# Three experts' inputs by 0-1 products instead of two, three of four relus on ScalarE, and a token copy moved into a wait

**Profile.** The page is one execution under the profiler, slowest core; times in us unless marked ns, Lnnn a source line. Parts: engine busy times, 40 slices in busy tenths (PEclk is TensorE's granted clock), DMA queues, the critical chain, the costliest instruction groups (busy, mean ns, idle before and its releaser), DMA issues. The chain is left out here.

```text
span 883.8 us, 17604 instructions
## 1 busy us (share of the span) xinstructions
PE 862.1 (98%) x5571; PEld 687.3 (78%) x5571; DVE 668.4 (76%) x2061; ACT 711.6 (81%) x1978; POOL 534.1 (60%) x796
## 2 busy tenths in 40 slices
PE   8999999999999999999999999999999999999994
PEld 7777877778877778777777777787777787767894
DVE  5878777777878687877778687977777777855884
ACT  5888888888888888888988888888888888873451
POOL 3655566576566755676566665676566656663454
PEclk9999999999999999999999999999999999999998
DMA  7000980000000000000000000000000000005960
GB/s 289 2 1 2 260 195 13 13 19 19 13 13 2 36 1 13 13 19 18 13 13 15 13 13 13 1 21 1 14 13 12 11 13 13 2 28 181 305 207 23
DMA packets 25197, 41.29 MB, mean 47 GB/s; under 512 B 3302, under 2 KB 17239, under 8 KB 24720
## 3 DMA queue, kind: packets, MB, share of 16 engines
q1 hardware_dynamic: 21456, 33.47, 12.5%
q0 software_dynamic: 3072, 5.94, 1.9%
q10 hardware_dynamic: 576, 0.75, 0.3%
HBM read 25.80 MB, written 16.82 MB: 48 GB/s over the span
## 5 line engine op out<-in xcount | busy, mean ns | idle before, releaser
L454 POOL TENSOR_SCALAR prob<-prob,rsum 128x128 f32<-128x128 f32 (+3 forms) x512 | 265.0, 538 | 220.1 <-DVE rsum L1242 214.3
L619 ACT ACTIVATE prob<-srow,nmax 128x512 f32<-128x512 f32 (+3 forms) x512 | 286.6, 561 | 64.4 <-DVE nmax L1230 61.2
L1230 DVE CUSTOM_DVE_ANT_0 srow<-bank,consts 128x512 f32<-128x512 f32 (+3 forms) x512 | 247.2, 488 | 85.8 <-issue 63.7
L876 PE MATMUL bank<-consts,prob 128*128 128x128 f32 x1280 | 201.9, 273 | 0.2 <-POOL prob L454 0.2
L876 PEld LDWEIGHTS bank<-consts,prob 128*128 128x128 f32 x1280 | 158.4, 141 | 22.8 <-POOL prob L454 0.5
L447 POOL TENSOR_TENSOR qlo<-qx,qhi 128x384 fp32r<-128x384 f32 x128 | 129.4, 1011 | 48.5 <-ACT qhi L584 47.3
L628 ACT ACTIVATE pt<-bank 128x384 f32<-128x384 f32 x318 | 152.3, 497 | 1.4 <-PE bank L876 1.3
L896 PE MATMUL bank<-pt,v 128*64 128x512 f32 (+3 forms) x1024 | 152.0, 439 | 0.3 <-issue 0.2
L866 PE MATMUL bank<-khi,qhi 128*128 128x512 f32 (+2 forms) x384 | 145.6, 379 | 2.6 <-DVE nmax L1230 1.9
L1247 DVE SCALAR_TENSOR_TENSOR qx<-bank,qbias,consts 128x512 f32<-128x512 f32 x128 | 94.1, 735 | 60.9 <-PE bank L831 60.9
L866 PE MATMUL bank<-khi,qlo 128*128 128x512 f32 (+2 forms) x384 | 130.2, 339 | 0.0
(11 more groups left out here) (196 smaller groups left out, 1417.1 us busy)
## 6 DMA issues: line engine op xcount, KB each, us to landing
xbuf<-fill SPq DMA_DIRECT2D x4, 1540.0 KB, 23.4
x<-xbuf SPq DMA_DIRECT2D x14, 385.0 KB, 4.2
raw<-in_w SPq DMA_DIRECT2D x16, 256.0 KB, 9.5
prob<-in_w SPq DMA_DIRECT2D x16, 256.0 KB, 4.9
h2T<-in_xt SPq DMA_DIRECT2D x8, 256.0 KB, 2.7
out<-row SPq DMA_DIRECT2D x8, 256.0 KB, 2.3
x<-in_x SPq DMA_DIRECT2D x1, 1792.0 KB, 12.6
modb<-mod_rows SPq DMA_DIRECT2D x1, 1536.0 KB, 8.4
```

The costliest lines, as they stand in the source:

```text
L454: end = gp.tensor_scalar(part, part, rsum[:, par, 4 * h + q:4 * h + q + 1], 1.0, ALU.mult, ALU.mult)
L619: act.activation(prob[:, par, h, QOFF[q]:QOFF[q] + P * (q + 1)], srow[:, k % 4, 0:P * (q + 1)], ACT.Exp, bias=nmax[:, par, k:k + 1], scale ...
L876: last = pe.transpose(out[:, n * P:(n + 1) * P], prob[:, par, h, QOFF[q] + k * P:QOFF[q] + (k + 1) * P], ident)
L1230: dve.tensor_tensor_reduce(out=srow[:, k % 4, 0:w], in0=scb[k % 2][:, 0:w], in1=mask[:, S - w:S], scale=-1.0, scalar=BIG, op0=ALU.add, op1 ...
```

**Timings so far.**

| what | value |
|---|---|
| median of 3 runs | 886.25 us |
| the profiled execution's own time | 885.63 us |
| its span | 883.8 us |
| TensorE busy | 862.1 us (98%) |
| VectorE busy | 668.4 us (76%) |
| ScalarE busy | 711.6 us (81%) |
| GpSimd busy | 534.1 us (60%) |
| granted clock of TensorE, 740 to 870 us | 1.00 |

**Reference program.**

```python
score = softmax(xf @ Wg + bg);  gate = max(score);  idx = argmax(score)
pos  = rank of the token among those of its expert
keep = pos < cap                                  # cap = 4096 / 16 = 256
buf[idx, pos] = xf                                # for the kept ones
h = relu(einsum('ecd,edh->ech', buf, W1) + b1)    # 128 -> 512
y = einsum('ech,ehd->ecd', h, W2) + b2            # 512 -> 128
out = where(keep, y[idx, pos] * gate, 0)
x = x + gb * out
```

**Change tried.** Three experts (`EARLY = 3`) are loaded early in place of two. Expert 0's 0-1 matrix is compared with `where`, the place before the limit of 256 is applied, so that it is written between the steps that apply the limit; its products stay fp32. Experts 1 and 2 take 0-1 matrices in fp32r tiles (`wvhi`, `wvlo`) and the rows split into a high part by ScalarE (`high_rows`) and a low part by VectorE (`rows_low`), two fp32r products per tile of tokens; these products stand after the first expert's and the second expert's `hidden`. The fills of TensorE ahead of the first product go from ten to five, with three behind it. The copy of the token numbers goes from `limits` to a place ahead of `mean_last`, and the limit is worked out before `gate_of`. ScalarE takes relus 0, 1 and 2 of each expert and VectorE the last. From expert 9 on, VectorE runs `output` of the same expert in a turn in place of the one before it.

```diff
-EARLY = 2
+EARLY = 3
+LAGGING = 9
...
-        iota = qx[:, 0, :]
-        onehot = v[:, 1, :, :]
+        iota = qx[:, :, :].rearrange("p h s -> p (h s)")[:, 0:EARLY * CAP]
+        onehot = [v[:, 1, :, 0:CAP], wvhi[:, :].rearrange("p (q c) -> p q c", c=CAP),
+                  wvlo[:, :].rearrange("p (q c) -> p q c", c=CAP)]
+        h2hi, h2lo = (t[:, :].rearrange("p (t d) -> p t d", d=D) for t in (vhi, vlo))
...
                 rows(e)
-                if e - EARLY < EARLY:
-                    other_columns(e - EARLY)
+                other_columns(e - EARLY)
+            for e in range(NSLOT - EARLY, EARLY):
+                other_columns(e)
...
+            def high_rows(i):
+
+                act.wait_ge(s["h2"], B + i)
+                act.activation(h2hi[:, 2 * i:2 * i + 2, :], row[:, 2 * i:2 * i + 2, 0:D], ACT.Copy)\
+                    .then_inc(s["h2h"], 1)
...
             gated_last()
+            high_rows(0)
+            high_rows(1)
...
-                    for n in range(0, NB, 2):
+                    for n in range(NB - 1):
                         act.wait_ge(s["hm"], NB * e + n + 1)
...
-            def early_end(e):
+            def early_first():
 
                 for q in range(QT):
-                    if e == 0:
-                        pe.wait_ge(s["oneh"], q + 1)
-                    last = pe.matmul(bank[e][:, 0:CAP], row[:, q, 0:D], onehot[:, q, e * CAP:(e + 1) * CAP],
+                    pe.wait_ge(s["h2"], B + q // 2)
+                    pe.wait_ge(s["oneh"], q + 1)
+                    last = pe.matmul(bank[0][:, 0:CAP], row[:, q, 0:D], onehot[0][:, q, :],
                                      start=False, stop=(q == QT - 1))
                 last.then_inc(s["tx"], 1)
 
+            def early_end(e):
+
+                pe.wait_ge(s["oneh"], QT * (e + 1))
+                pe.wait_ge(s["h2l"], 1)
+                for i, part in enumerate((h2hi, h2lo)):
+                    for q in range(QT):
+                        last = pe.matmul(bank[e % 2][:, 0:CAP], part[:, q, :], onehot[e][:, q, :],
+                                         start=False, stop=(i == 1 and q == QT - 1))
+                last.then_inc(s["tx"], 1)
+
             pe.wait_ge(s["xlh"], 16 * EARLY)
-            for e in range(EARLY):
-                early_start(e)
-            fill_in(10)
-            pe.wait_ge(s["h2"], B + 1)
-            for e in range(EARLY):
-                early_end(e)
+            early_start(0)
+            early_start(1)
+            fill_in(5)
+            early_first()
+            fill_in(3)
...
             def down(e, r):
 
-                pe.wait_ge(s["hh2"], 2 * e + 1)
+                wait(pe, "y", ST * (e - 1))
                 for t in range(ST):
                     for n in range(NB):
-                        if t == 0:
-                            pe.wait_ge(s["hr" if n % 2 == 0 else "hh2"], 2 * e + n // 2 + 1)
+                        if t == 0 and n < NB - 1:
+                            pe.wait_ge(s["hr"], (NB - 1) * e + n + 1)
+                        if t == 0 and n == NB - 1:
+                            pe.wait_ge(s["hh2"], e + 1)
...
-                    if EARLY <= e + 1 < E:
+                    if e + 1 < EARLY:
+                        if e > 0:
+                            early_start(e + 1)
+                        early_end(e + 1)
+                    elif e + 1 < E:
                         pe.wait_ge(s[f"xl{(e + 1) % NSLOT}"], 16 * ((e + 1) // NSLOT) + 16)
                         turn_e(e + 1, r + 1)
                     down(e, r)
...
+            def token_last():
+
+                dve.wait_ge(s["scat"], 64 * (B - 1))
+                dve.tensor_copy(row[:, :, 3 * D:RW], token[:, (B - 1) * QT:B * QT][:, :, None]).then_inc(s["thr"], 1)
+
+            def limits_last(b):
+
+                dve.wait_ge(s["oh"], b)
+                dve.tensor_scalar(tmp1, emax, -float(CAP), float((E + 1) * CAP), ALU.mult, ALU.add)\
+                    .then_inc(s["tok"], 1)
+
+            def one_of(e, q):
+
+                source = where if e == 0 else tmp2
+                dve.tensor_scalar(onehot[e][:, q, :], iota[:, e * CAP:(e + 1) * CAP], source[:, q:q + 1], None,
+                                  ALU.is_equal).then_inc(s["oneh"], 1)
+
             def route_last(b):
 
-                link(dve.tensor_tensor(late, where, tmp1, ALU.is_ge))
-                link(dve.scalar_tensor_tensor(tmp2, late, float(NOWHERE), where, ALU.mult, ALU.add))
+                dve.wait_ge(s["iota"], 16)
+                dve.wait_ge(s["tok"], 1)
+                dve.tensor_tensor(late, where, tmp1, ALU.is_ge).then_inc(s["tok"], 1)
+                one_of(0, 0)
+                dve.wait_ge(s["tok"], 2)
+                dve.scalar_tensor_tensor(tmp2, late, float(NOWHERE), where, ALU.mult, ALU.add).then_inc(s["tok"], 1)
+                one_of(0, 1)
+                dve.wait_ge(s["tok"], 3)
                 dve.tensor_copy(sidx[:, :], tmp2).then_inc(s["idx"], 1)
-                dve.wait_ge(s["iota"], 16)
-                for q in range(QT):
-                    dve.tensor_scalar(onehot[:, q, :], iota, tmp2[:, q:q + 1], None, ALU.is_equal)\
-                        .then_inc(s["oneh"], 1)
+                one_of(0, 2)
+                one_of(0, 3)
+
+            def rows_low():
+
+                dve.wait_ge(s["h2h"], 2)
+                dve.tensor_tensor(h2lo, row[:, :, 0:D], h2hi, ALU.subtract).then_inc(s["h2l"], 1)
...
             low_w1(1, 1)
+            token_last()
             mean_last()
             gating(B, otb[:, 0:QT * E], E)
-            for part in (choice, gate_of, limits, place, route_last):
+            for part in (choice, limits_last, gate_of, place, route_last):
                 part(B)
...
             def relu(e, par):
-                for n in range(1, NB, 2):
+                n = NB - 1
...
+            one_of(1, 0)
+            one_of(1, 1)
             low_x(0, 0)
+            one_of(1, 2)
+            one_of(1, 3)
+            rows_low()
 
             for e in range(E - 1):
                 relu(e, e % 2)
+                if e == 0:
+                    for q in range(QT):
+                        one_of(2, q)
                 low_x(e + 1, 1 - e % 2)
-                if e:
+                if 0 < e <= LAGGING:
                     output(e - 1)
                 if e + 2 < E:
                     low_w1(e + 2, e % 2)
-            output(E - 2)
+                if e >= LAGGING:
+                    output(e)
             relu(E - 1, 1)
```

More of the change, by code:

```diff
@@ L191, in program @@
                  "dch pch va1 va2 x2 rst2 rs2 xh h2a h2 lt le lg lge lm lex oh gate gg pre prx idx scat filled x2st "
-                 "xlh iota oneh xl0 xl1 xl2 xl3 xl4 thr w0 w1 w2 w3 w4 w5 w6 w7 w1h w1l tx xt xl hm hr hh2 ym y yi ysc0 ysc1 ysc2 ysc3").split()
+                 "xlh iota oneh h2h h2l tok xl0 xl1 xl2 xl3 xl4 thr w0 w1 w2 w3 w4 w5 w6 w7 w1h w1l tx xt xl hm hr hh2 ym y yi ysc0 ysc1 ysc2 ysc3").split()
         s = {n: sem("s_" + n) for n in names}
@@ L1075, in early_start @@
                 for t in range(ST):
-                    pe.matmul(bank[e][:, t * P:(t + 1) * P], slots[:, e, t, 0:D], ident,
+                    pe.matmul(bank[e % 2][:, t * P:(t + 1) * P], slots[:, e, t, 0:D], ident,
                               start=(t == 0), stop=False)
-            def early_end(e):
+            def early_first():
                 for q in range(QT):
-                    if e == 0:
-                        pe.wait_ge(s["oneh"], q + 1)
-                    last = pe.matmul(bank[e][:, 0:CAP], row[:, q, 0:D], onehot[:, q, e * CAP:(e + 1) * CAP],
+                    pe.wait_ge(s["h2"], B + q // 2)
+                    pe.wait_ge(s["oneh"], q + 1)
+                    last = pe.matmul(bank[0][:, 0:CAP], row[:, q, 0:D], onehot[0][:, q, :],
                                      start=False, stop=(q == QT - 1))
                 last.then_inc(s["tx"], 1)
-            pe.wait_ge(s["xlh"], 16 * EARLY)
-            for e in range(EARLY):
-                early_start(e)
-            fill_in(10)
-            pe.wait_ge(s["h2"], B + 1)
-            for e in range(EARLY):
-                early_end(e)
+            def early_end(e):
[6 more added lines that the diff above has]
+                last.then_inc(s["tx"], 1)
+            pe.wait_ge(s["xlh"], 16 * EARLY)
+            early_start(0)
[3 more added lines that the diff above has]
+            fill_in(3)
             def turn_e(e, r):
@@ L1546, in relu @@
             def relu(e, par):
-                for n in range(1, NB, 2):
-                    dve.wait_ge(s["hm"], NB * e + n + 1)
-                    dve.tensor_scalar(hid[:, par, n, :], bank[2 + n][:, 0:CAP], smallT[:, bass.ds(16 + NB * e + n, 1)],
-                                      0.0, ALU.add, ALU.max).then_inc(s["hh2"], 1)
+                n = NB - 1
+                dve.wait_ge(s["hm"], NB * e + n + 1)
```

(2 more changed lines are left out.)

**Effect.** The kernel needs nearly the same time, 0.29% less.

The changed kernel takes 883.56 us (median of 14 runs, 882.59 to 885.03) against 885.95 us for the kernel before (14 runs): a ratio of 0.9971 with a 95% interval from 0.9963 to 0.9978, some 2.4 us less. The profiled execution took 884.27 us, 0.7 us above that median, with a span of 882.5 us against 883.8 us, so the two traces show only 1.3 us of it; the granted clock of TensorE is 1.00 from 800 to 870 us in both.

What follows compares the result with a forecast made beforehand. From about 820 us TensorE was taken to bound the kernel without gaps, plus the tail behind the last product. 886.25 - 1.4 (front) - 1.5 (tail) = 883.35, say 883.4 us, range 881.8 to 885.3.

Steps and rivals of the forecast that it cites:

- Front, first step: Before the first hidden product: only expert 0's fp32 products stand there and start earlier, so it comes 1.4 us sooner.
- Front, second step: Later products of experts 1 and 2 cost 0.12 us each, about 1.9 us together, filling TensorE's 1.90 us wait for rows.
- Front, the step that failed: Routing stretch to the end: net gain 1.4 + 1.9 - 1.9 = 1.4 us, expert 3's rows landing before they are needed.
- Middle: Middle experts' turns: TensorE bounds each, three relus fit on ScalarE, VectorE is just free for its one; nothing gained.
- Tail: Behind the last product: last `down` loses its 0.77 us wait, expert 13's two GpSimd issues leave earlier; 1.5 us gained.
- The strongest way to the other side: Every turn: a relu reaches `down` 0.3 us late, 16 turns give back 4.8 us, about 888.2 us; slower had chance 0.08.

**Why the prediction was right in its sum and wrong in its steps.**

The forecast was 883.4 us, the measurement 883.56 us. The sum was 1.4 us at the front (a third expert's input made from products, a shorter routing chain), nothing in the turns of the middle experts, 1.5 us in the tail behind the last expert's `hidden` (its products with W1, which `down` follows with those with W2). Only the tail came as forecast. The front's gain was won and, in the traces, lost again one expert later. In the middle two unforeseen terms of 0.9 us cancelled. That the sum came so near is in part luck: it promised 2.9 us, the medians give 2.4 us, and the two traces, added up by stages, 1.6 us.

The main cause of the measured gain is VectorE's lighter and reordered work behind the routing: one relu per expert in place of two, and the late experts' outputs a turn sooner. With these alone the kernel took 884.56 us against 886.03 us, 1.5 us less, most of it by the relus (alone 885.38 against 886.64 us, 1.3 us less). The third early expert is not the main cause. With the front half alone (third early expert, split products, token copy) the kernel took 887.16 us against 886.03 us, no gain; beside the other half it is worth the remaining 0.9 us, and with the loads in a better order 2.7 us (881.84 against 884.56 us). The halves lean on each other: two kernels with the new front and the old output order, which differ by the relus alone, took 887.16 us with two relus on VectorE and 884.24 us with one, so that beside the early front the third relu on ScalarE is worth 2.9 us.

- Front, first step (the first hidden product 1.4 us sooner): right in size. Counted from VectorE's residual step of the last batch, the common point of the traces, it starts 12.03 us later in place of 13.37 us, 1.34 us sooner. Of this, 1.02 us lie ahead of the first fp32 product (9.04 us behind the residual in place of 10.06 us) and 0.32 us between that product and `hidden`. The places that the scatter needs were ready only 0.17 us sooner, though the copy of 0.66 us had left the chain, since the limit, moved ahead, took 0.71 us where it had taken 0.33 us, ending with GpSimd's step as the token copy had done. The Trainium skill, SBUF — State Buffer, section "SBUF: two separate sides", says that GpSimd and some kinds of VectorE instructions share a port pair, which the one that starts first holds for its whole instruction. The limit's and the old copy's end times, within 0.03 us of a GpSimd step's, agree with that; the moved copy does not show it, as its 0.17 us from 803.09 us lie inside a GpSimd step of 0.54 us from 802.75 us. No run here tested it.
- Front, second step (later products of experts 1 and 2 at 0.12 us each, in TensorE's old gap): right, and `hidden` of expert 2 starts 1.64 us sooner. An fp32 product of 256 columns took 1.97/4 = 0.49 us, an fp32r one 0.12 us. The Trainium skill, FP8 and Floating Point Precision, section "TensorE Precision Notes", gives four passes to a true fp32 product. The two times agree with that.
- Front, the step that failed ("Net: 1.4 + 1.9 - 1.9 = 1.4 us": the sooner first product, the later products and the gap that they fill, with the rest carried to the end): only expert 3's rows were looked at as the next load in the way. Expert 0's other columns (residual, gate factors, token numbers) are issued behind those rows, and VectorE's output step of expert 0, `output(0)`, reads them. In the kernel before, `output(0)` began at 821.39 us without waiting; in the kernel after, VectorE was there 1.55 us sooner, counted from the residual, and the columns landed 1.1 us later. VectorE stood 2.22 us, TensorE 1.21 us and then some 0.4 us more, and the 1.64 us were gone by expert 3. With the columns of experts 0 and 1 issued ahead of the rows of experts 3 and 4 the kernel took 881.84 us, 1.7 us less, and `output(0)` waited for nothing. The columns landed 5.04 us after their issue behind the rows, and 3.2 us after it when issued first. The Trainium skill, DMA: Bandwidth & Descriptors, section "Queues, rings and completion order", says that each DMA engine takes the descriptors of a ring in their order. The two landings agree with that. Why the columns landed later in the kernel after than the 3.7 us of the kernel before stays open: they took 4.8 and 5.1 us also in the two kernels with changed relus whose front and loads are as before.
- Middle ("Nothing gained"): two terms were missed that cancel. The third relu on ScalarE takes 0.15 us from every second turn, 3.58 to 3.43 us, as VectorE's two relus had stood behind its split of a later expert's W1 there and held up `down`: with the relus alone changed, twelve turns took 41.12 us in place of 42.06 us. The switch of the output order at expert 9, where VectorE does two outputs in one turn of 4.32 us, takes 0.87 us back.
- Tail (1.5 us, by a wait of the last `down` that goes and two scatters less in GpSimd's queue): right. From the last `hidden` to the last scatter it is 6.40 us in place of 7.95 us. It is GpSimd's queue and not the relu: with the output left one expert behind, but three relus on ScalarE, it stayed at 8.01 us.
- The strongest way to the other side, a relu 0.3 us late in every turn, did not come: all but one of the twelve turns behind expert 3 take 3.42 or 3.43 us.

What stays open is 0.8 us of the 2.4 us: the two profiled executions, compared from the residual on, differ by 1.64 - 1.65 + 0.06 + 1.55 = 1.6 us. The profiled execution after lies 0.7 us above its median, and it was late ahead of the change: its residual starts at 800.01 us, that of the three other kernels with the new front at 799.26 to 799.46 us. That does not touch the 1.6 us. The quick landing of the columns in the one trace of the kernel before may bear on the rest: VectorE waited for them 0.45 us with the relus alone changed and 1.07 us with relus and output order changed, so other executions of the kernel before may lose time there which the traced one did not. No second trace of it was taken, so this is not shown.

**What to carry to other kernels.**

When a stage starts earlier, list every load that its consumers read, also the late and small ones, in the order in which the queue issues them; one that the trace shows no wait for may only have had 0.6 us of slack, and its landing may differ by a microsecond between traces. An engine that works in order passes a wait on to all that stands behind it: VectorE's wait for one output's columns stopped TensorE through the end of that output, which frees a PSUM bank, and through a relu. Two halves of a change measured alone don't add up where one of them makes room on the engine that the other one stalls; time both halves and the whole.

**What was not expected of the hardware.**

SyncE's issue of the second load behind the scatter's wait took 0.47 us in the kernel before and in the run of the front half alone, but 1.25 to 1.53 us in the five other traces, with the same queue and place, whatever the load: the time of an issue is not a constant of its kind. A row of the timeline of the kernel after, from SyncE's queue:

```profile
817.16 1.27 SPq L297 DMA_DIRECT2D x<-xbuf  x1
```

The second load behind the scatter's wait landed 3.7 us after its issue in the kernel before and 4.8 to 5.4 us after it in the six other traces, while the first one landed 3.1 to 3.5 us after its issue in all seven. The length of the second issue does not explain it: with the front half alone the issue took 0.47 us, as before, and the load landed after 4.9 us.

GpSimd's scatters of 128 rows leave at an even pace, 1.27 us from start to start (four from 870.58 to 874.40 us), so the number of them left at the end is itself a cost.
